# A graph attention layer: next transpose ahead of the next score quarter, second subtraction ahead of the third maximum pass, epsilon and offset on GpSimd

**Profiler page.** One profiled execution on the slowest core, in us unless ns is written; L12 is line 12 of the kernel. 1 busy time (PEld: TensorE's weight loads), 2 busy tenths in 40 slices (PEclk: granted clock), 3 DMA queues, 4 the chain that ended last, 5 costly groups with the idle time before them and its releaser, 6 DMA issues.

```text
span 619.9 us, 18266 instructions
## 1 busy us (share of the span) xinstructions
PE 587.5 (95%) x6530; PEld 431.9 (70%) x6530; DVE 554.6 (89%) x1022; ACT 463.8 (75%) x599; POOL 453.5 (73%) x294
## 2 busy tenths in 40 slices
PE   6988999999999999999999999999999999999973
PEld 4454777777777777677777777777777777777762
DVE  4789899999999999999999999999999999999942
ACT  4556777877778787878777787878787787878771
POOL 1026877887778777887778777887788777887761
PEclk9988999999999999999999999999999999999997
DMA  8999999999999999999999999999999999999662
GB/s 182 211 216 204 178 183 168 192 189 196 185 175 183 182 187 183 180 188 191 183 175 183 185 191 176 183 188 190 183 173 183 191 187 176 184 188 189 126 120 56
DMA packets 285249, 111.39 MB, mean 180 GB/s; under 512 B 266800, under 2 KB 275760, under 8 KB 284720
## 3 DMA queue, kind: packets, MB, share of 16 engines
q1 hardware_dynamic: 276448, 77.61, 65.8%
q0 software_dynamic: 8784, 33.56, 34.9%
HBM read 69.73 MB, written 2.10 MB: 116 GB/s over the span
## 4 chain that ended last, share of the span: by engine, by line
issue 38%; DVE 24%; PE 12%; DMA 11%; ACT 8%; POOL 3%; DVEq 2%; SPq 1%; POOLq 1%; ACTq 0%
DVE rows L499 12%; DMA dt_parts<-d_parts 6%; ACT rows L391 5%; DVE mask L486 4%; PE ps L665 4%; DVE p_lo L510 3%; DMA q_lo<-dt_parts 2%; PE ps L681 2%; PE ps L675 2%; POOL d_parts L307 2%; ACT p_hi L397 2%; DVE maxes L499 1%; DMA mask<-in_adj_dram 1%; PE ps L682 1%; DMA x_rows<-in_x_dram 1%
## 5 line engine op out<-in xcount | busy, mean ns | idle before, releaser
L499 DVE CUSTOM_DVE_ANT_0 rows<-ps,mask 128x1024 f32<-128x1024 f32 x256 | 307.4, 1219 | 29.7 <-PE ps L675 15.8
L391 ACT ACTIVATE rows<-rows,shift,exp_scale 128x2048 f32<-128x2048 f32 x128 | 268.8, 2100 | 0.0
L307 POOL TENSOR_TENSOR d_parts<-rows,d_parts 128x2048 f16<-128x2048 f32 x64 | 262.2, 4097 | 1.7
L302 POOL CAST d_parts<-rows 128x2048 f16<-128x2048 f32 x64 | 121.0, 1891 | 120.3 <-ACT rows L391 107.4
L397 ACT CAST p_hi<-ps 128x1024 f16<-128x1024 f32 x128 | 128.4, 1003 | 53.1 <-PE ps L675 53.1
L510 DVE TENSOR_TENSOR p_lo<-ps,p_hi 128x1024 f16<-128x1024 f32 x128 | 156.2, 1220 | 7.6 <-ACT p_hi L397 7.5
L665 PE MATMUL ps<-k_split,q_hi 128*128 128x512 f16 x512 | 154.4, 384 | 5.8 <-DVE maxes L499 4.4
L665 PE MATMUL ps<-k_split,q_lo 128*128 128x512 f16 x512 | 153.7, 382 | 0.0
L675 PEld LDWEIGHTS ps<-ident,rows 128*128 128x128 f32 x1024 | 113.6, 141 | 49.0 <-DVE p_lo L510 25.2
L675 PE MATMUL ps<-ident,rows 128*128 128x128 f32 x1024 | 136.3, 276 | 7.4 <-ACT rows L391 2.6
L681 PE MATMUL ps<-v_split,p_hi 128*128 128x128 f16 x1024 | 103.9, 220 | 0.8 <-DVE active L525 0.8
(11 more groups left out here) (65 smaller groups left out, 411.7 us busy)
## 6 DMA issues: line engine op xcount, KB each, us to landing
x_cols<-in_adj_dram POOLq DMA_DIRECT2D x58, 512.0 KB, 7.0
mask<-in_adj_dram POOLq DMA_DIRECT2D x3, 1024.0 KB, 9.1
x_rows<-in_x_dram SPq DMA_DIRECT2D x4, 512.0 KB, 5.8
out_dram<-normed SPq DMA_DIRECT2D x32, 64.0 KB, 5.9
q_hi<-dt_parts SPq DMA_DIRECT2D x4, 256.0 KB, 11.5
q_lo<-dt_parts SPq DMA_DIRECT2D x4, 256.0 KB, 13.6
dt_parts<-d_parts SPq DMA_TRANSPOSE x64, 8.7
q_hi<-dt_parts SPq DMA_DIRECT2D x4, 192.0 KB, 5.2
```

Source lines behind the costliest of these rows:

```text
L302: nc.gpsimd.tensor_copy(d_parts[:, h, 0, :], rows[:, h, SEND_COLS]).then_inc(send_hi_ready, 1)
L307: nc.gpsimd.tensor_tensor(d_parts[:, h, 1, :], rows[:, h, SEND_COLS], d_parts[:, h, 0, :], ALU.subtract)\
L391: nc.scalar.activation(rows[:, h, c], rows[:, h, c], ACT.Exp, bias=shift[:, h:h + 1], scale=exp_scale[:, :], accum_out=sums[:, par, h, par ...
L499: nc.vector.tensor_tensor_reduce(out=rows[:, h, c], in0=wide_scores(par), in1=mask[:, tile_par, c], scale=1.0, scalar=2 * MASKED, op0=ALU. ...
```

**Old kernel.**

- median of 3 runs: 621.84 us
- profiled execution, its own time: 622.41 us
- its span: 619.9 us
- TensorE matmul busy: 587.5 us (95%)
- VectorE busy: 554.6 us (89%)
- ScalarE busy: 463.8 us (75%)
- GpSimd busy: 453.5 us (73%)
- score read (L499), 256 times: 307.4 us, 1219 ns each
- exponential (L391), 128 times: 268.8 us, 2100 ns each
- subtraction of the lower part (L510), 128 times: 156.2 us, 1220 ns each
- copy of the upper part (L397), 128 times: 128.4 us, 1003 ns each

**Computes.**

```python
q = (x @ Wq).reshape(N, HEADS, DH)            # N = 4096, HEADS = 2, DH = 64
k = (x @ Wk).reshape(N, HEADS, DH)
v = (x @ Wv).reshape(N, HEADS, DV)
scores = jnp.einsum('nhd,mhd->hnm', q * SCALE, k)
scores = jnp.where(adj[None, :, :] > 0, scores, NEG_INF)
attn = jax.nn.softmax(scores, axis=-1)
sat = jnp.einsum('hnm,mhd->nhd', attn, v).reshape(N, V_DIM)
out = jnp.concatenate([sat[:SIZE_U] @ weightr, sat[SIZE_U:] @ weightd], axis=0)
out = jax.nn.leaky_relu(out + bias, negative_slope=0.01)
return _layernorm(x + out, axis=-1)           # eps = 1e-5
```

**Patch.** TensorE issues the first transpose of the next unit ahead of the first score quarter of the next slot, where it stood behind it. VectorE no longer waits for transposes before a read, since the scores that it waits for are now issued behind them; its second subtraction stands ahead of the third read, and for one head the second read stands ahead of the mask. The addition of epsilon and the product that gives the normalisation's offset move from VectorE to GpSimd. GpSimd's two waits ahead of its cast change places.

```diff
@@ gpsimd
             def upper_send(unit, h, tile):
+                wait(pool, sent[h], 16 * tile)
                 wait_apart(pool, probs_send, unit + 1)
-                wait_apart(pool, sent[h], 16 * tile)
...
             def inverse_deviation(t, par):
-                pool.wait_ge(moments_ready, 2 * t + 2)
-                nc.gpsimd.tensor_tensor(rstd[:, par:par + 1], moments[:, par, 1:2], power[:, :], ALU.pow)\
+                wait_apart(pool, moments_ready, t + 1)
+                nc.gpsimd.tensor_scalar(rstd[:, par:par + 1], moments[:, par, 1:2], EPS, None, ALU.add)\
+                  .then_inc(lifted, 1)
+                pool.wait_ge(lifted, t + 1)
+                nc.gpsimd.tensor_tensor(rstd[:, par:par + 1], rstd[:, par:par + 1], power[:, :], ALU.pow)\
                   .then_inc(rstd_ready, 1)
+            def offset_of(t, par):
+                wait_apart(pool, rstd_ready, t + 1)
+                nc.gpsimd.tensor_scalar(offset[:, par:par + 1], moments[:, par, 0:1], -1.0, rstd[:, par:par + 1],
+                                        ALU.mult, ALU.mult).then_inc(offset_ready, 1)
@@ vector, mask_max
-                if before is not None:
-                    if j < TURNS:
-                        dve.wait_ge(turned, 2 * before + j + 1)
-                    elif j == TURNS:
-                        dve.wait_ge(send_lo_ready, before + 1)
+                if before is not None and j == TURNS:
+                    dve.wait_ge(send_lo_ready, before + 1)
@@ vector, pair
                     take(0)
                     lower_turn(2 * unit, 2 * k)
-                    if h == 1 and not last:
-                        mask_half(tile + 2, r, 0)
-                    elif h == 0 and not (first and r == 0) and not (last and r == 1):
-                        mask_half(tile + 1, 1 - r, 1)
-                    if h == 1:
+                    if h == 0:
+                        if not (first and r == 0) and not (last and r == 1):
+                            mask_half(tile + 1, 1 - r, 1)
+                        if not first:
+                            statistics(tile - 2, r)
+                        take(1)
+                    else:
+                        take(1)
+                        if not last:
+                            mask_half(tile + 2, r, 0)
                         invert_sums(tile, r)
-                    elif not first:
-                        statistics(tile - 2, r)
-                    take(1)
-                    take(2)
-                    if h == 1 and not (first and r == 0):
-                        slope(tile - 1)
+                        if not (first and r == 0):
+                            slope(tile - 1)
                     lower_turn(2 * unit + 1, 2 * k + 1)
                     if h == 1 and not (first and r == 0):
                         leaky(tile - 1)
+                    take(2)
                     take(3)
                     if h == 0 and not first:
                         mean_variance(tile - 2, r)
-                    elif h == 1 and not first:
-                        offset_of(tile - 2, r)
                     if not end:
                         top_of(unit + 2, h)
-                    if h == 0 and not first:
-                        add_eps(tile - 2, r)
@@ tensor, pair
                     ahead(3)
+                    if not (last and k == 3):
+                        turn(2 * unit + 2, 2 * k + 2, unit + 1, 1 - h)
                     if not (last and k >= 1):
                         score(g + WIDE, 0, 1 - h, tile + 1 + h, ORDER[0])
-                    if not (last and k == 3):
-                        turn(2 * unit + 2, 2 * k + 2, unit + 1, 1 - h)
                     attend_turned(2 * unit, 2 * k, unit, tile, h)
```

More of the change, by code:

```diff
@@ L158, in gnn_layer @@
         moments_ready = sem("moments_ready")
+        lifted = sem("lifted")
         rstd_ready = sem("rstd_ready")
@@ L359, in pair @@
                             inverse_deviation(tile - 2, r)
+                            offset_of(tile - 2, r)
                     if not (last and k == 3):
@@ L377, in _ @@
                 inverse_deviation(t, t % 2)
+                offset_of(t, t % 2)
         @block.scalar
@@ L534, in mean_variance @@
                 nc.vector.bn_aggr(moments[:, par, :], stats[:, :]).then_inc(moments_ready, 1)
[L536 to L545, removed]
             nc.vector.memset(peaks[:, 7:8], 0.0).then_inc(peaks_ready, 1)
@@ L653, in _ @@
                 mean_variance(t, t % 2)
-                add_eps(t, t % 2)
-                offset_of(t, t % 2)
         @block.tensor
```

**Forecast.** A ring across ScalarE, TensorE and VectorE, about 8.67 us per unit, was taken as the bound; 0.88 us added less about 0.1 is 0.78 us, over some 60 units 47 us, giving 668 us, range 640 to 682.

**Effect.** Change in run time: +7.9%.

| | median | lowest to highest |
|---|---|---|
| before | 621.92 us | 620.69 to 627.22, 4 runs |
| changed | 671.32 us | 669.92 to 672.18, 4 runs |

The changed kernel is slower by 49.4 us; the ratio is 1.0788, with a 95% interval of 1.076 to 1.0815. The page of the changed kernel, whose profiled execution took 672.18 us, begins with these lines; under them stand the groups for score read, exponential, transpose and subtraction, with the idle time ahead of each and what ended it.

The account below looks back on a forecast made before the run.

Parts of the forecast that it names:

- A ring of about 8.67 us per unit: ScalarE's exponential, TensorE's transpose, VectorE's first score read and subtraction, second transpose, ScalarE's copy, next exponential: bounds the steady part, mean 8.67 us.
- Four score matmuls, 0.88 us, enter the ring: TensorE: the next unit's first-quarter score matmuls, behind the transpose, no longer run during the exponential; about 0.88 us added per unit.
- The first score read carries the delay to everything behind it: VectorE: this read waits for exponential, transpose and scores in turn, so everything behind it comes later; 0.88 us per unit.
- The earlier subtraction gives back 0.1 us per unit: VectorE's second subtraction, moved ahead of the third score read, gives TensorE only about 0.1 us per unit.
- Small operations on VectorE and the offset lie off the ring: Two tiny VectorE operations per tile and ScalarE's wait for the offset go away; no gain counted in the sum.
- The sum: 0.88 less 0.1, 0.78 us over 60 units, 47 us: Whole kernel: net 0.78 us per unit over some 60 units, 47 us added, about 668 us.
- The way to about 605 us: Early exponential, next first read not held: VectorE's own work bounds, its 0.2 to 0.7 us gaps close; chance of faster 0.13.

**Why the prediction was right, and where a step was off.**

Two words first: a unit is one head of one tile of 128 rows, and the ring is the circle of waits that each unit goes round once, from ScalarE's exponential through TensorE's first transpose and its second one to ScalarE's copy and the next exponential. Its rounds come in two lengths, a long one and a short one, one for each head.

The main cause: the change puts the next transpose, which must wait for ScalarE's exponential, ahead of four score matmuls that TensorE used to run during that exponential, so TensorE idles where it used to work. With this exchange alone in the kernel before, it took 670.31 us against 621.84; the full change took 671.32. In the steady part TensorE stood idle 0.88 us per unit ahead of the transpose, waiting for the exponential, where it had 0.07 us idle per unit before.

- **A ring of about 8.67 us per unit, led from the first transpose over VectorE's first score read and subtraction to the second transpose, bounds the kernel: right in length, only partly in path.** Between 110 and 550 us of the trace before a unit takes 8.73 us. But in the long kind of round the second transpose started 0.45 us after the subtraction had ended (307.28 against 305.61 + 1.22 = 306.83), as TensorE was still at other work; in the short one it was 0.13 us (315.66 against 315.53). TensorE was full in the same stretch (436.4 of 440 us busy, though with modelled ends), which the prediction didn't say. No run separates this full TensorE from the ring as the bound of the kernel before; both mean that an idle gap in TensorE lengthens the unit.
- **Four score matmuls, 0.88 us, enter the ring: right in size.** The two kinds of round grew from 8.95 and 8.39 to 9.78 and 9.24 us. From the second transpose to the next first one it took 4.40 us before and 4.37 after; the growth is between the first and the second, from 4.54 to 5.40 and from 3.98 to 4.88 us. With only two of the four matmuls behind the transpose the kernel took 641.9 us, 41% of the loss.
- **The first score read carries the delay to everything behind it: wrong in the carrier.** The scores do hold up that read, by 0.3 to 0.6 us, but in the long round it starts only 0.38 us later behind the exponential than before (4.46 us after its start against 4.08), while the round grew by 0.83. The chain that ended last runs through TensorE's own order: transpose, scores, weighing, scores, second transpose. In the long round the second transpose starts 0.9 us after the subtraction it needs has ended (331.03 against 328.92 + 1.22 = 330.14). With the scores moved 0.69 us of matmuls further back, the long round kept its length (9.70 us), the short one grew by 0.43 and 0.73 in turn, and the kernel took 688.14 us, not the 709 to 718 estimated for the read as carrier. The sum didn't suffer, since the same 0.88 us stands in both paths; that is luck.
- **The earlier subtraction gives back 0.1 us per unit: not found.** From the start of the exponential to the transpose it takes 2.36 us before (300.38 to 302.74) and 2.32 us after (323.31 to 325.63), and the exchange without the earlier subtraction took 670.31 us, no longer than the full change that has it.
- **Small operations on VectorE and the offset lie off the ring: nothing speaks against it.** Their move to GpSimd alone gave 623.47 us, ratio 1.0034 (0.9998 to 1.007).
- **The sum: 0.88 less 0.1, 0.78 us over 60 units, 47 us, against 49.4 measured: near, in part by luck.** Over the whole steady part a unit grew by 0.80 us (8.73 to 9.53), and so less than the 0.88 us of matmuls. But the earlier subtraction isn't what took the rest off, since with TensorE's exchange alone, the subtraction in its old place, a unit takes 9.51 us. The kernel before already had 0.07 us of idle time per unit, and it rose to 0.88.
- **The way to about 605 us, on which the exponential comes early enough that transposes and scores never hold a read: it didn't come.** TensorE waited for the exponential 1.11 us in one kind of round and 0.66 in the other. Nor was there room for it: in all seven kernels a unit costs TensorE 8.6 to 8.8 us without its idle time, and 605 us would need about 8.46 (an estimate, 8.73 less 17 us over 62 units).

VectorE's new order was judged only as off the ring. Alone, with TensorE's old order, it made the kernel 695.57 us: the third read frees the banks of the next scores, and the transpose stood behind those scores. TensorE's new order takes the transpose out from behind them, so in the full change this loss doesn't appear. Each of the two orders is thus enough to slow the kernel, and neither one put back would give 622 us again: with VectorE's put back, and the small operations too, it is the 670.31 us above, and with TensorE's put back, and the small operations too, it is 695.57.

The Trainium skill, "Perfetto Trace Analysis", section "Optimization Strategy", reads a gap that repeats on the engine that should be saturated as something that can mean too few buffers. Here the gap of 1.11 us repeats with the same buffers that had 0.07 us of idle time per unit before; it comes from the order of issue.

**What to carry to other kernels.**

On an engine that works strictly in order, what stands ahead of a wait fills the wait, and what stands behind it can lengthen the ring: put work whose operands are ready in front of the instruction that waits for the slowest other engine. Before exchanging two instructions, write down for each what it waits for and when that is ready; with TensorE's exchange alone, the third read had freed the banks of the scores at about 324.6 us, and the transpose could start only at 326.03, 1.4 us later. And a reordering on one engine must be judged with the orders of the others: VectorE's cost 74 us against one order of TensorE and nothing that shows against the other.

**What else the runs showed of the hardware.**

GpSimd's cast of 128x2048 took 1.89 us in the kernel before, but 2.29 us in every second slot of the changed one. There it starts while VectorE writes the mask (bf16, 0.69 us), in the timeline of the changed kernel:

```profile
331.20 0.69 DVE L498 TENSOR_SCALAR mask<-x_cols 128x2048 bf16<-128x2048 bf16 x1
```

```profile
321.63 1.89 POOL L303 CAST d_parts<-rows 128x2048 f16<-128x2048 f32 x1 [1.94 <-ACT rows L403]
...
331.35 2.29 POOL L303 CAST d_parts<-rows 128x2048 f16<-128x2048 f32 x1 [1.58 <-ACT rows L403]
```

With VectorE's order alone it took 2.21 us in the same position, and with the move to GpSimd alone 2.08 us where it began inside a mask operation. It also goes the other way. With the changed kernel's scores one step later, the cast starts first, and it is the mask operation that is longer, 1.82 us for 0.69, in every second unit; it ends 0.55 us after the cast:

```profile
337.55 1.89 POOL L303 CAST d_parts<-rows 128x2048 f16<-128x2048 f32 x1 [1.49 <-ACT rows L403]
```

```profile
338.17 1.82 DVE L498 TENSOR_SCALAR mask<-x_cols 128x2048 bf16<-128x2048 bf16 x1
```

In both cases the one that starts second is the longer. The Trainium skill, "GPSIMD Engine Reference", section "Specifications", has GpSimd's interfaces to SBUF shared with VectorE, with contention from some VectorE instructions; the 0.4 us of the cast and the 1.1 us of the mask are in line with that, but no run isolated which property of the mask operation does it. The longer cast costs nothing that shows in the changed kernel, where GpSimd waited 123.4 us ahead of its casts for the exponential; whether the longer mask costs time, no run shows.
